# Adjacency attention with two norms: centred squares from the row sum, mean on GpSimd, single spans for batches 12 and 13

**Profiler page.** One profiled execution on the slowest core, in us unless ns is written; L12 is line 12 of the kernel. 1 busy time (PEld: TensorE's weight loads), 2 busy tenths in 40 slices (PEclk: granted clock), 3 DMA queues, 4 the chain that ended last, 5 costly groups with the idle time before them and its releaser, 6 DMA issues.

```text
span 119.7 us, 1700 instructions; the slowest of 8 cores (118.6 to 119.7 us)
## 1 busy us (share of the span) xinstructions
PE 109.0 (91%) x596; PEld 97.6 (82%) x596; DVE 87.2 (73%) x223; ACT 65.5 (55%) x138; POOL 9.9 (8%) x28
## 2 busy tenths in 40 slices
PE   6989999999999999999999999999999999998200
PEld 6758888999888889999888889999888799997100
DVE  1529237899869676598799577448788996999982
ACT  4126074812954655945333835377626356889890
POOL 3000000000001120000002020000200204140410
PEclk9999999999999999999999999999999999999955
DMA  3999999994000000004307000000000000200306
GB/s 95 183 262 335 347 346 276 277 182 87 3 0 0 3 5 0 0 0 103 162 0 268 0 0 0 0 0 0 5 0 0 0 3 0 97 35 0 131 14 249
DMA packets 4183, 10.38 MB, mean 87 GB/s; under 512 B 592, under 2 KB 2128, under 8 KB 4176
## 3 DMA queue, kind: packets, MB, share of 16 engines
q1 hardware_dynamic: 4176, 10.29, 28.8%
HBM read 8.72 MB, written 1.57 MB: 86 GB/s over the span
## 4 chain that ended last, share of the span: by engine, by line
PE 77%; DVE 10%; DMA 5%; issue 2%; ACT 2%; SPq 1%; POOL 1%; DVEq 0%
PE tile L359 16%; PE tile L360 16%; PE tile L361 16%; PE c_bank L372 5%; DMA z<-w_feat_dram 5%; PE u_bank L361 4%; PE u_bank L359 4%; PE u_bank L360 4%; PE tile L372 3%; PE tile L496 2%; PE c_bank L480 2%; PE c_bank L478 2%; PE c_bank L485 2%; DVE residual L1010 2%; DVE z L1002 1%
## 5 line engine op out<-in xcount | busy, mean ns | idle before, releaser
L611 ACT ACTIVATE m_hi<-tile 128x512 fp32r<-128x512 f32 x21 | 12.3, 597 | 19.9 <-PE tile L361 15.9
L359 PE MATMUL tile<-ht_hi,w_hi 128*128 128x512 f32 x54 | 21.3, 394 | 0.0
L360 PE MATMUL tile<-ht_lo,w_hi 128*128 128x512 f32 x54 | 21.2, 393 | 0.0
L361 PE MATMUL tile<-ht_hi,w_lo 128*128 128x512 f32 x54 | 21.1, 391 | 0.0
L895 DVE TENSOR_TENSOR m_lo<-tile,m_hi 128x512 fp32r<-128x512 f32 x21 | 14.1, 682 | 5.4 <-ACT m_hi L611 5.4
L359 PE MATMUL tile<-w_hi,ht_hi 128*128 128x384 f32 x48 | 16.4, 341 | 0.0
L360 PE MATMUL tile<-w_lo,ht_hi 128*128 128x384 f32 x48 | 16.2, 337 | 0.0
L361 PE MATMUL tile<-w_hi,ht_lo 128*128 128x384 f32 x48 | 16.2, 337 | 0.0
L359 PE MATMUL u_bank<-m_hi,ht_hi 128*128 128x256 f32 x48 | 13.8, 289 | 0.0
L361 PE MATMUL u_bank<-m_hi,ht_lo 128*128 128x256 f32 x48 | 13.5, 282 | 0.0
L360 PE MATMUL u_bank<-m_lo,ht_hi 128*128 128x256 f32 x48 | 13.5, 282 | 0.0
(11 more groups left out here) (105 smaller groups left out, 215.7 us busy)
## 6 DMA issues: line engine op xcount, KB each, us to landing
residual<-x_tok_dram SPq DMA_DIRECT2D x2, 768.0 KB, 5.0
z<-w_feat_dram SPq DMA_DIRECT2D x6, 192.0 KB, 6.2
residual<-w_feat_dram SPq DMA_DIRECT2D x2, 576.0 KB, 14.9
out_dram<-residual SPq DMA_DIRECT2D x3, 384.0 KB, 2.4
adj<-adj_pair_dram SPq DMA_DIRECT2D x2, 512.0 KB, 11.8
x_in<-x_feat_dram SPq DMA_DIRECT2D x3, 256.0 KB, 6.2
x_in<-x_feat_dram SPq DMA_DIRECT2D x1, 768.0 KB, 11.5
hlin<-w_feat_dram SPq DMA_DIRECT2D x1, 576.0 KB, 9.0
```

What stands on the lines that cost most here:

```text
L359: nc.tensor.matmul(dst, lhs_hi, rhs_hi, start=first, stop=False)
L360: nc.tensor.matmul(dst, lhs_hi, rhs_lo, start=False, stop=False)
L361: return nc.tensor.matmul(dst, lhs_lo, rhs_hi, start=False, stop=last)
L611: nc.scalar.activation(m_hi[:, t % HC, t // HC, :], place(key)[:], ACT.Copy)\
```

**Old kernel.**

| what | value |
|---|---|
| time, median of 3 runs | 122.39 us (121.59 to 123.02) |
| profiled execution, its own time | 121.75 us |
| span of its slowest core | 119.7 us (all cores 118.6 to 119.7) |
| busy: TensorE, VectorE, ScalarE, GpSimd | 109.0, 87.2, 65.5, 9.9 us |
| chain that ended last, by engine | TensorE 77%, VectorE 10%, DMA 5%, issue 2%, ScalarE 2%, GpSimd 1% |

**Computes.**

```python
for l in range(2):                                   # h: (64, 128, 384)
    m_left  = einsum('bsh,oh->bso', h, W_left[l])
    m_right = einsum('bsh,oh->bso', h, W_right[l])
    u_left  = einsum('bih,bjh->bij', h, m_left)  / sqrt(384)
    u_right = einsum('bih,bjh->bij', h, m_right) / sqrt(384)
    u = u_left * triu(adj) + u_right * triu(adj, 1).swapaxes(1, 2)
    e = exp(u) * adj
    attention = e / (e.sum(axis=2, keepdims=True) + 1e-10)
    ctx = attention @ (h @ W_lin[l].T + b_lin[l])
    h = relu((ctx - mean) / (std_ddof1 + 1e-3) * ln_a[l] + ln_b[l])
y = x + h
out = (y - y.mean(-1)) / sqrt(y.var(-1) + 1e-5)
```

**Modification.** Five things change. The final norm's squares take `(sum - 384*y)^2` with the row sum as the bias, so they no longer wait for the mean, and their sum is scaled by 1/384^3. The mean is made on GpSimd. Batches 12 and 13 are single spans; ACT_ROOTS goes from 7 to 8, so spans 4 to 7 (batches 8 to 13) keep GpSimd's scale and shift, and batches 14 and 15 keep ScalarE's root. Batch 15's statistics are made by ScalarE's squares in place of VectorE's bn_stats and bn_aggr. Batch 14's store is issued from ScalarE's queue. The order of calls changes on all engines' lists; the core of the diff shows the last part of them. On TensorE's list the linear part, transposes, scores and context of several batches change places between batch 2 and batch 11, and the list from project(3, 3) on stays as it was.

```diff
@@ -37,7 +37,7 @@
 
 PE_BIAS = 14
 
-ACT_ROOTS = 7
+ACT_ROOTS = 8
 
 assert NG == 2 and L == 2 and G == 4
 
@@ -67,16 +67,17 @@
 
 
 
-SPANS = [(k, k + 2) for k in range(0, BATCHES - 2, 2)] + [(BATCHES - 2, BATCHES - 1), (BATCHES - 1, BATCHES)]
+PAIRED = 12
+SPANS = [(k, k + 2) for k in range(0, PAIRED, 2)] + [(k, k + 1) for k in range(PAIRED, BATCHES)]
 FIRST_OUT_SPAN = LAYER1 // 2
 
 
 def span_of(k):
-    return k // 2 if k < BATCHES - 1 else len(SPANS) - 1
+    return k // 2 if k < PAIRED else k - PAIRED // 2
 
 
 def u_bank_of(k):
-    return k // 2 % 2 if k < BATCHES - 2 else k - (BATCHES - 2)
+    return k // 2 % 2 if k < PAIRED else k % 2
 
 
 def scores_before(k):
@@ -184,8 +185,6 @@
         out_sum = sb("out_sum", [P, BATCHES])
         minus_mean = sb("minus_mean", [P, BATCHES])
         out_square_sum = sb("out_square_sum", [P, BATCHES])
-        out_stats = sb("out_stats", [P, 6])
-        out_moments = sb("out_moments", [P, 2])
         out_var = sb("out_var", [P, BATCHES])
         out_scale = sb("out_scale", [P, BATCHES])
         out_shift = sb("out_shift", [P, BATCHES])
@@ -347,8 +344,6 @@
             for g, b in ((0, 0), (0, 2), (1, 0)):
                 sp.wait_ge(result_done, g * G + b + 2)
                 sp.dma_start(out[g, :, b:b + 2], residual[g][:, b:b + 2]).then_inc(stored, DMA)
-            sp.wait_ge(result_done, LAYER1 - 1)
-            sp.dma_start(out[1, :, 2], residual[1][:, 2]).then_inc(stored, DMA)
             sp.wait_ge(late_result_done, 1)
             sp.dma_start(out[1, :, 3], residual[1][:, 3]).then_inc(stored, DMA)
             sp.wait_ge(stored, DMA * 5)
...
@@ -668,20 +663,15 @@
 
             def out_squares(k):
                 g, b = group(k), place_in_group(k)
-                act.wait_ge(mean_done, span_of(k) - FIRST_OUT_SPAN + 1)
-                nc.scalar.activation(z[g][:, b], residual[g][:, b], ACT.Square, bias=minus_mean[:, k:k + 1],
-                                     accum_out=out_square_sum[:, k:k + 1]).then_inc(out_squares_done, 1)
+                act.wait_ge(summed_done, k - LAYER1 + 1)
+                nc.scalar.activation(z[g][:, b], residual[g][:, b], ACT.Square, bias=out_sum[:, k:k + 1],
+                                     scale=-float(H), accum_out=out_square_sum[:, k:k + 1]).then_inc(out_squares_done, 1)
 
             def out_root(s):
                 k0, k1 = SPANS[s]
-                if s < len(SPANS) - 1:
-                    act.wait_ge(out_squares_done, k1 - LAYER1)
-                    nc.scalar.activation(out_var[:, k0:k1], out_square_sum[:, k0:k1], ACT.Sqrt,
-                                         bias=out_eps[:], scale=1.0 / H).then_inc(act_out_root_done, 1)
-                else:
-                    act.wait_ge(out_moments_done, 1)
-                    nc.scalar.activation(out_var[:, k0:k1], out_moments[:, 1:2], ACT.Sqrt,
-                                         bias=out_eps[:]).then_inc(act_out_root_done, 1)
+                act.wait_ge(out_squares_done, k1 - LAYER1)
+                nc.scalar.activation(out_var[:, k0:k1], out_square_sum[:, k0:k1], ACT.Sqrt,
+                                     bias=out_eps[:], scale=1.0 / H ** 3).then_inc(act_out_root_done, 1)
 
             def output(k):
                 g, b = group(k), place_in_group(k)
@@ -693,121 +683,130 @@
                                      bias=out_shift[:, k:k + 1], scale=out_scale[:, k:k + 1])\
                   .then_inc(result_done, 1)
 
+            def store(k):
+                g, b = group(k), place_in_group(k)
@@ ScalarE order, from output(8) @@
             output(8)
             exponent(6)
+            out_squares(10)
+            out_squares(11)
+            attention_high(6)
+            exponent(7)
+            hlin_high(12)
             output(9)
-            attention_high(6)
-            out_squares(11)
             hlin_high(13)
-            exponent(7)
             attention_high(7)
+            exponent(8)
+            attention_high(8)
             squares(12)
+            exponent(9)
             squares(13)
-            exponent(8)
-            root_table()
-            hlin_high(14)
-            attention_high(8)
             output(10)
             output(11)
+            attention_high(9)
+            hlin_high(14)
+            root_table()
             hlin_high(15)
             squares(14)
-            ln_root(7)
+            ln_root(8)
             out_squares(12)
+            squares(15)
             out_squares(13)
-            squares(15)
-            ln_root(8)
+            ln_root(9)
+            output(12)
             out_squares(14)
-            out_root(7)
-            output(12)
             output(13)
+            out_root(8)
+            out_squares(15)
+            out_root(9)
             output(14)
-            out_root(8)
+            store(14)
```

VectorE's functions:

```diff
@@ -1009,22 +1008,8 @@
                     dve.wait_ge(residual_landed[g], DMA)
                 nc.vector.scalar_tensor_tensor(out=residual[g][:, b], in0=z[g][:, b], scalar=0.0,
                                                in1=residual[g][:, b], op0=ALU.max, op1=ALU.add,
-                                               accum_out=out_sum[:, k:k + 1] if k < BATCHES - 1 else None)\
+                                               accum_out=out_sum[:, k:k + 1])\
                   .then_inc(summed_done, 1)
-
-            def out_mean(s):
-                k0, k1 = SPANS[s]
-                dve.wait_ge(summed_done, k1 - LAYER1)
-                nc.vector.tensor_scalar(minus_mean[:, k0:k1], out_sum[:, k0:k1], -1.0 / H, None, ALU.mult)\
-                  .then_inc(mean_done, 1)
-
-            def out_statistics(k):
-
-                dve.wait_ge(summed_done, k - LAYER1 + 1)
-                nc.vector.bn_stats(out_stats[:], residual[group(k)][:, place_in_group(k), :])\
-                  .then_inc(out_stats_done, 1)
-                dve.wait_ge(out_stats_done, 1)
-                nc.vector.bn_aggr(out_moments[:], out_stats[:]).then_inc(out_moments_done, 1)
 
             def out_scales(s):
                 k0, k1 = SPANS[s]
@@ -1034,15 +1019,17 @@
             def out_shifts(s):
 
                 k0, k1 = SPANS[s]
+                dve.wait_ge(mean_done, s - FIRST_OUT_SPAN + 1)
                 dve.wait_ge(act_scale_done, s - ACT_ROOTS + 1)
                 nc.vector.tensor_tensor(out_shift[:, k0:k1], minus_mean[:, k0:k1], out_scale[:, k0:k1], ALU.mult)\
                   .then_inc(act_shift_done, 1)
 
             def late_output(k):
                 g, b = group(k), place_in_group(k)
+                dve.wait_ge(mean_done, span_of(k) - FIRST_OUT_SPAN + 1)
                 dve.wait_ge(act_scale_done, span_of(k) - ACT_ROOTS + 1)
-                nc.vector.tensor_scalar(residual[g][:, b, :], residual[g][:, b, :], out_moments[:, 0:1],
-                                        out_scale[:, k:k + 1], ALU.subtract, ALU.mult)\
+                nc.vector.tensor_scalar(residual[g][:, b, :], residual[g][:, b, :], minus_mean[:, k:k + 1],
+                                        out_scale[:, k:k + 1], ALU.add, ALU.mult)\
                   .then_inc(late_result_done, 1)
 
```

The end of VectorE's list of calls:

```diff
             hlin_bias(12)
-            out_mean(5)
             merge_sides(6)
             gate_scores(6)
+            merge_sides(7)
+            attend(6)
+            gate_scores(7)
+            attention_low(6)
+            hlin_bias(13)
             hlin_low(12)
-            attend(6)
-            hlin_bias(13)
-            attention_low(6)
-            merge_sides(7)
-            gate_scores(7)
-            hlin_low(13)
             attend(7)
             merge_sides(8)
             gate_scores(8)
+            hlin_low(13)
+            attend(8)
             attention_low(7)
+            merge_sides(9)
+            gate_scores(9)
+            attention_low(8)
+            gained(12)
             row_eps(12)
-            gained(12)
+            attend(9)
             gained(13)
             row_eps(13)
-            attend(8)
             ln_scales(6)
+            ln_scales(7)
             scale_offset(12)
+            attention_low(9)
             scale_offset(13)
             hlin_low(14)
             relu_residual(12)
             relu_residual(13)
-            attention_low(8)
-            out_mean(6)
             hlin_low(15)
             row_eps(14)
             gained(14)
-            ln_scales(7)
+            ln_scales(8)
             scale_offset(14)
+            gained(15)
+            row_eps(15)
             relu_residual(14)
-            row_eps(15)
-            out_mean(7)
-            gained(15)
-            ln_scales(8)
+            ln_scales(9)
             scale_offset(15)
-            out_scales(7)
             relu_residual(15)
-            out_shifts(7)
-            out_statistics(15)
             out_scales(8)
+            out_shifts(8)
+            out_scales(9)
             late_output(15)
```

(252 more changed lines are left out.)

12 lines of the change are left out of this document (5 added, 7 removed), and 6 rows, old and new, of the table TILES.

**Outcome.** The kernel now needs 1.7% more time.

The change made the kernel slower: 124.25 us (median of 4 runs, 123.85 to 124.75) against 122.12 us before (median of 4 runs, 121.59 to 123.02). The ratio is 1.0168, with a 95% interval from 1.0094 to 1.0243: slower by about 1.7%, and whether by more than 2% is open. The median before moved from 122.39 us with its fourth execution. The profiled execution took 124.75 us. In some executions two or four cores ran, in pairs, at a granted clock of 0.81 or 0.82 and took some 12 us longer; such executions are left out of the times and ratios of the kernels, and such cores out of the core medians and stretches.

What follows compares the result with a forecast made beforehand. TensorE was taken to set the pace up to about 110 us, with only the tail behind the last context free to move. Terms -0.1 - 0.1 + 0.5 gave about +0.3 us, so 122.6 us, range 121.4 to 123.8 us.

Steps and rivals of the forecast that it cites:

- a change within 1%: Whole kernel's time: chance 0.65, against 0.15 for faster by over 1% and 0.20 for slower by over 1%.
- the term of +0.5 us for ScalarE's wait on GpSimd: End of ScalarE's list: batch 15's squares, behind output 13 and a root, start near 116.0 and not 115.5, 0.5 us lost.
- the prediction had +0.3: Tail behind the last context: the sum -0.1 - 0.1 + 0.5, about +0.3 us, less savings by the reordered lists.
- Less whatever the reordered lists save earlier: Ahead of the tail: the reordered lists may save some time, to be taken off about +0.3 us; no size given.
- That TensorE's end could hardly come earlier: Up to about 110 us: TensorE sets the pace, busy 9.98 of 10 us, and none of its work is removed.
- The gain of 0.1 us from squares in place of VectorE's two instructions: Batch 15's statistics in the tail: ScalarE's squares take 0.70 us where VectorE's two steps took 0.81, gaining 0.1 us.
- The gain on VectorE from the means: VectorE's list in the tail: the means gone from it gain about as much again, 0.1 us.

**Why the prediction was wrong.**

The prediction was 122.6 us, at most 123.8 us, and called a change within 1% the likeliest. Measured were 124.25 us and a ratio of 1.0168.

The main cause of the slowdown is the end of ScalarE's list. Batch 15's statistics were put on ScalarE behind output 13, and output 13 needs batch 13's scale and shift, which GpSimd makes on its own after batch 12's. On core 0 ScalarE stood idle for 0.94 us ahead of output 13, which then ran from 115.66 us, when the row sum of batch 15 was there, and the squares started only at 116.46. From batch 15's relu_residual to its output the kernel took 2.76 us in place of 1.93, 0.83 us more on the median core. With output 13 moved behind batch 15's root alone this was 1.94 us, but the kernel gained nothing, as three stores then left within 0.61 us and the stretch behind grew from 3.18 to 4.2 us. With batch 13's mean made earlier and batch 15's statistics back on VectorE it was 1.94 us too, and the ratio to the kernel before was 1.0074 in place of 1.0168.

Point by point:

- The step that failed is the term of +0.5 us for ScalarE's wait on GpSimd. The mechanism was right, and its size was wrong: 0.83 us. The prediction gave each of the two spans the 1.67 us that one pair took before, 3.35 us from batch 12's start to batch 13's end. Batch 12's chain took less, 1.18 us, and batch 13's 2.27 us, since batch 13's mean is made inside the chain and GpSimd's short instructions lasted longer beside VectorE's long ones; together 3.53 us. And VectorE reached batch 15's relu_residual 0.21 us sooner, which ScalarE, held by output 13, could not use, so that this only lengthened the wait. From the last context to the last output the two stretches make 6.30 us in place of 5.68, +0.62 us, where the prediction had +0.3. With batch 13's mean moved ahead alone, the time from relu_residual to output was 2.17 us on five cores of eight; on the other three it stayed at 2.76 us, as GpSimd's root of batch 12 took 0.99 to 1.00 us there and not 0.57.
- A term was missing. As output 14 stands behind batch 15's root, it ends together with the last output, and the stores of both leave within 0.2 us. From the start of the last output to the end it took 3.18 us, not 2.84. With the store of batch 14 back on SyncE's queue this stayed at 3.20 us, so the queue alone does not account for it. That the two stores delay each other fits all the kernels measured, but was not shown by itself.
- "Less whatever the reordered lists save earlier" had the wrong sign. From the end of the first projections to the last scores matmul the kernel took 86.15 us, not 85.81, +0.34 us. With the old front lists it took 85.9 us. Which swap of the lists costs this was not tried.
- That TensorE's end could hardly come earlier was right: it came later.
- The gain of 0.1 us from squares in place of VectorE's two instructions did not come: without the wait the stretch is 1.94 us against 1.93.
- The gain on VectorE from the means was 0.21 us (3.75 to 3.54 us from the last context to batch 15's relu_residual), with a reordered list in it, where 0.1 us was forecast. It did not reach the end, as said above; counting it beside the wait was a mistake.

Together the stretches give +0.83 +0.34 +0.34 -0.21 -0.03, that is +1.27 us. The forecast had +0.3 us. The core medians give +1.5 us, and the times of the slowest core +2.13 us with an interval of about 1.15 to 2.97 us (0.94% and 2.43% of 122.12 us). In the profiled executions the rest over 1.27 us lies in the start, up to the last matmul of the first projections, which moves by as much between the cores of one kernel (17.86 to 20.42 us in the changed one). None of it was shown to come from the change.

**What to carry to other kernels.**

When work moves to an engine that runs its list in order, price the place in the list and not the work: ask what the call ahead of it waits for. Statistics that take 0.7 to 0.8 us on either engine came 0.83 us later because an output with a slow supplier stood ahead of them. A gain on an engine that then waits for the held one is worth nothing. And when two results become ready at one moment, their stores do too; the stretch behind the last output was 0.34 us longer here, and the move that cured the wait lengthened it by 1 us more.

**What the runs showed of the hardware.**

GpSimd's small instructions last much longer beside some of VectorE's. In the changed kernel's core 0, the mean of one column took 0.60 us from 114.47 and ended 0.08 us after VectorE's scalar_tensor_tensor (114.37 to 114.99). The shift took 0.47 us from 115.16 and ended 0.05 us after the next one (115.02 to 115.58). The same shift for batch 12, beside none of these, took 0.19 us. The root of batch 12's one column has two lengths. On 50 cores, over the changed kernel and six variants of it (without six cores at a granted clock of 0.81), it took 0.57 us on 35 and 0.97 to 1.00 us on 15. All that started up to 0.046 us behind VectorE's scalar_tensor_tensor were of the short kind, all that started 0.048 us or more behind it of the long kind, and both kinds stand at 0.047 us. The long kind ended 0.43 us after VectorE's instruction. Between cores of one kernel it made the stretch from batch 15's relu_residual to its output 0.3 us longer with batch 14's store on SyncE's queue (3.09 and 2.76 us), and 0.6 us longer with batch 13's mean made earlier (2.76 and 2.17 us). That the start decides is read from these traces and was not tried by itself.

The Trainium skill, "SBUF — State Buffer", section "SBUF: two separate sides", says that VectorE and GpSimd share a pair of ports under an exclusive lock, which a VectorE instruction with two SBUF inputs can hold for its whole length against a GpSimd instruction that reads SBUF. The trace agrees: both held instructions (0.60 and 0.47 us) end 0.05 to 0.08 us after VectorE's.

The start differs from core to core: the cores of the changed kernel finish the first projections between 17.86 and 20.42 us, and from there to the last scores matmul they agree within 0.15 us. Part of it is waiting (1.05 us ahead of and within the first projections on core 6, 0.09 us on core 3), and part the first matmuls themselves, of which nine lasted 0.63 us on core 6 and none on core 0, 0.39 us being the usual length.
